# Two-layer convolution and neighbour fold: fold sum kept in PSUM, cover term on ScalarE, eight pair distances on TensorE, last clamp behind the selection logic

## What was changed

- The nine-product sum of a channel stays in PSUM: behind the last item of a channel, four f16 matmuls subtract the constant offset and two f32 matmuls add x. ScalarE copies the result to `act_a` (`summed`) in place of VectorE's `onto_x`.
- Five product buffers in place of four; the loops over the seven chunks of VectorE, ScalarE and TensorE are written out.
- Six of twelve items, in place of eight, have their high byte widened by ScalarE; the other six take two passes of VectorE.
- The cover term comes from ScalarE alone, as a linear function of x for each of 32 column groups (`covered`), 32 passes per layer over 540 elements at most; the TensorE matmuls against `all_nine` and the ScalarE copies of `inside` go.
- Eight pairs in place of six go by TensorE, three, two, two and one from channels 0 to 3. The small adds of their parts move from GpSimd to VectorE.
- The clamps of channels 0 and 1 come after sums 20 and 28 in place of 27 and 31, the signs are taken between the squares, and the clamp of channel 3 comes behind the selection logic.
- The stored factors lie by channel, and a gather names only the channels that it reads.

```diff
-NBUF = 4
+NBUF = 5
...
+LESS = (4624.0, 5780.0)
+assert P * sum(LESS) == OFFSET
...
-NAPART = 6
-APART, WHOLE = WHOLE[:NAPART], WHOLE[NAPART:]
+PE_PAIRS = (3, 2, 2, 1)
+NAPART = sum(PE_PAIRS)
+APART = [[job for job in WHOLE if job[1] == c][:PE_PAIRS[c]] for c in range(CG)]
+APART = [job for jobs in APART for job in jobs]
+WHOLE = [job for job in WHOLE if job not in APART]
...
-CLAMP_AT = {27: 0, 31: 1, 34: 2}
+CLAMP_AT = {20: 0, 28: 1, 34: 2}
...
+COVERS = [(g, max(EDGE, g * GW), min(W - EDGE, (g + 1) * GW)) for g in range(GN)]
...
+APART_READS = [max([0] + [n + 1 for n, job in enumerate(APART) if c in (job[1], job[4])]) for c in range(CG)]
...
-HIGH_ACT = [m for m in range(ITEMS) if m % K != K - 1]
+HIGH_ACT = [m for m in range(ITEMS) if m % 2]
...
-            eng.scalar_tensor_tensor(out=pt[:, m % NBUF, k0:k1 + 1, :], in0=wins, scalar=weight[:, j:j + 1], in1=f,
+            eng.scalar_tensor_tensor(out=pt[:, (t * ITEMS + m) % NBUF, k0:k1 + 1, :], in0=wins, scalar=weight[:, j:j + 1], in1=f,
...
-                    sp.dma_start(kept[L][:, c * FA:(c + 1) * FA], shared[:, c * FA:(c + 1) * FA]).then_inc(s_kept[c], 16)
+                    sp.dma_start(kept[L][c], shared[:, c * FA:(c + 1) * FA]).then_inc(s_kept[c], 16)
...
-                pool.wait_ge(s_part, APARTS * (L + 1))
-                link(pool.tensor_tensor(apart[:, :, 0:2], apart[:, :, 0:2], apart[:, :, 2:4], ALU.add))
-                for n, job in enumerate(APART):
-                    ins = pool.tensor_tensor(stat[:, job[0]:job[0] + 1], apart[:, n, 0:1], apart[:, n, 1:2], ALU.add)
-                ins.then_inc(s_apart, 1)
...
-                                            kept[L].rearrange("p (e o) -> (p e) o", o=1),
+                                            kept[L][0:LAST_C[j] + 1].rearrange("c p (e o) -> (c p e) o", o=1),
...
-                def inside(k):
-
-                    act.wait_ge(s_term, STEPS_PE * L + APARTS + k + 1)
-                    c, r = divmod(k, TERM_STEP)
-                    n = TERM_ROWS * TERM_BANKS
-                    to = xa[:, c, EDGE + r * n:EDGE + (r + 1) * n, EDGE:W - EDGE]
-                    src = banks[:, TERM_BANKS * (k % 2):TERM_BANKS * (k % 2 + 1), 0:TERM_ROWS * WI]
-                    act.activation(to.rearrange("p (b r) w -> p b r w", b=TERM_BANKS),
-                                   src.rearrange("p b (r w) -> p b r w", w=WI), ACT.Copy).then_inc(s_xterm, 1)
+                def covered(n):
+
+                    g, first, last = COVERS[n]
+                    rows = xa[:, :, EDGE:RA - EDGE, first:last]
+                    act.activation(rows, rows, ACT.Identity, scale=cover_by[:, g:g + 1],
+                                   bias=cover_less[:, g:g + 1]).then_inc(s_covered, 1)
...
-                    act.wait_ge(s_term, STEPS_PE * L + APARTS + TERM_STEP * (c + 1))
+                    act.wait_ge(s_apartmm, APARTS * L + PARTS * APART_READS[c])
...
+                act.wait_ge(s_by, L + 1)
                 edge(0)
-                square_apart(0)
-                square_apart(1)
-                edge(1)
-                square_apart(2)
-                square(0)
-                square_apart(3)
-                edge(2)
-                for k in range(4, APARTS):
+                covers = iter(range(len(COVERS)))
+                sign_at = {PARTS * max(APART_READS[:c + 1]) + 1: c for c in range(CG - 1)}
+                for k in range(APARTS):
                     square_apart(k)
-                    if k % PARTS == 1 and k // PARTS < CG:
-                        square(k // PARTS)
+                    if k in sign_at:
+                        sign(sign_at[k])
+                    elif k - 1 in sign_at:
+                        magnitude(sign_at[k - 1])
+                    else:
+                        for n in itertools.islice(covers, 2 if k % PARTS == 1 else 1):
+                            covered(n)
+                    if k in (2, 5):
+                        edge(k // 3 + 1)
+                    if k in (4, 6, 8, 10):
+                        square(k // 2 - 2)
                 for c in range(CG):
-                    for k in range(TERM_STEP):
-                        inside(TERM_STEP * c + k)
-                    sign(c)
-
-                def chunk(t):
+                    if PARTS * max(APART_READS[:c + 1]) + 1 >= APARTS:
+                        sign(c)
+                        magnitude(c)
+                        for n in itertools.islice(covers, 8):
+                            covered(n)
+                    elif PARTS * max(APART_READS[:c + 1]) + 2 >= APARTS:
+                        magnitude(c)
+                for n in covers:
+                    covered(n)
+
+                def summed(t, c):
+
+                    act.wait_ge(s_pe, t * ITEMS + (ITEMS * NCH * L + CRED_PE + K * (c + 1)))
+                    rows = act_a[:, bass.ds(t * CW + c * FA, CW)].rearrange("p (h e) -> p h e", h=2)
+                    act.activation(rows, banks[:, 2 * c:2 * c + 2, 0:HB], ACT.Copy).then_inc(s_xadd, 1)
+
+                def chunk(t, first_chunk):
                     for m in range(ITEMS):
-                        first, second = halves_of(m)
+                        c, rest = divmod(m - LAG - 4, K)
+                        if rest == 0 and (c >= 0 or not first_chunk):
+                            summed(t if c >= 0 else t - 1, c % CG)
+                        first, second = halves_of(t, m)
                         products_done(act, t, L, LAST_OF_M[m])
-                        act.activation(first.bitcast(I16), pt[:, m % NBUF].rearrange("p k e -> p (k e)"), ACT.Copy,
+                        act.activation(first.bitcast(I16), pt[:, (t * ITEMS + m) % NBUF].rearrange("p k e -> p (k e)"), ACT.Copy,
                                        bias=-0.5, scale=2.0).then_inc(s_q, 1)
                         if m in HIGH_ACT:
                             act.wait_ge(s_q, t * ITEMS + (ITEMS * NCH * L + m + 1))
                             act.activation(second.bitcast(F16), first.bitcast(I8)[:, 1::2], ACT.Copy,
                                            bias=BY + HIGH).then_inc(s_high, 1)
 
-                with act.Fori(0, NCH) as t:
-                    chunk(t)
+                for t in range(NCH):
+                    chunk(t, t == 0)
+                summed(NCH - 1, CG - 2)
+                summed(NCH - 1, CG - 1)
...
+                link(dve.tensor_scalar(cover_by[:, :], rstd_a[:, :], nine[:, 0:1], None, ALU.mult))
+                link(dve.tensor_tensor(cover_less[:, :], cover_by[:, :], less_a[:, :], ALU.mult))
+                dve.tensor_scalar(cover_by[:, :], cover_by[:, :], 1.0, None, ALU.add).then_inc(s_by, 1)
...
+                dve.wait_ge(s_part, APARTS * (L + 1))
+                link(dve.tensor_tensor(apart[:, :, 0:2], apart[:, :, 0:2], apart[:, :, 2:4], ALU.add))
+                for n, job in enumerate(APART):
+                    ins = dve.tensor_tensor(stat[:, job[0]:job[0] + 1], apart[:, n, 0:1], apart[:, n, 1:2], ALU.add)
+                ins.then_inc(s_apart, 1)
...
-                for c in range(len(CLAMP_AT), CG):
-                    clamp(c)
-                dve.wait_ge(s_clamp, CG * (L + 1))
...
+                for c in range(len(CLAMP_AT), CG):
+                    clamp(c)
+                dve.wait_ge(s_clamp, CG * (L + 1))
...
-                def onto_x(t, c):
-                    dve.wait_ge(s_pe, t * ITEMS + (ITEMS * NCH * L + CRED_PE + K * (c + 1)))
-                    rows = act_a[:, :].rearrange("p (c e) -> p c e", c=CG)[:, c, bass.ds(t * CW, CW)]\
-                        .rearrange("p (h e) -> p h e", h=2)
-
-                    dve.scalar_tensor_tensor(out=rows, in0=banks[:, 2 * c:2 * c + 2, 0:HB], scalar=-OFFSET, in1=rows,
-                                             op0=ALU.add, op1=ALU.add).then_inc(s_xadd, 1)
-
                 def finish(t, m, first):
 
                     if m >= LAG or not first:
                         floors(t if m >= LAG else t - 1, (m - LAG) % ITEMS)
-
-                    c, rest = divmod(m - LAG - 4, K)
-                    if rest == 0 and (c >= 0 or not first):
-                        onto_x(t if c >= 0 else t - 1, c % CG)
...
-                chunk(0, True)
-                with dve.Fori(1, NCH) as t:
-                    chunk(t, False)
+                dve.wait_ge(s_covered, len(COVERS) * (L + 1))
+                for t in range(NCH):
+                    chunk(t, t == 0)
                 for m in range(ITEMS - LAG, ITEMS):
                     floors(NCH - 1, m)
-                onto_x(NCH - 1, CG - 2)
-                onto_x(NCH - 1, CG - 1)
...
-                pe.wait_ge(s_part, APARTS * (L + 1))
-                with pe.Fori(0, CG // 2) as q:
-                    for k in range(2 * TERM_STEP):
-
-                        pe.wait_ge(s_xterm, q * (2 * TERM_STEP) + (CRED_TERM + TERMS * L + k - 1))
-                        for b in range(TERM_BANKS):
```

(94 more changed lines are left out.)

6 lines of the change are left out of this document (removed).

## The program it belongs to

```python
# _L1_conv_ref / _L3_conv_ref, feature = _gn(x); G = 16, K = 3, Cg = 4
slices = [feature[:, :, ki:ki + Hm, kj:kj + Wm] for ki in range(K) for kj in range(K)]
patches = jnp.stack(slices, axis=2)
motif = patches.reshape(B, G, Cg * 9, L).reshape(B, G, 9, Cg, L)
gram = jnp.einsum('bgjcl,bgjdl->bgjcd', motif, motif)
sq = jnp.einsum('bgjcl,bgjcl->bgjc', motif, motif)
d2 = sq[..., :, None] + sq[..., None, :] - 2.0 * gram
d2 = jnp.where(eye, jnp.inf, d2)
nn_idx = jnp.argmin(d2, axis=-1)
u_max = jnp.max(nn_idx, axis=-1)
c_max = jnp.sum(nn_idx == u_max[..., None], axis=-1).astype(feature.dtype)
motif_nn = jnp.take_along_axis(motif, u_max[..., None, None], axis=3)
term = jnp.floor(motif * motif_nn * c_max[..., None, None] / Cg)
out_ser = motif * batch_mask + term            # batch_mask is 0 for image 0
ser2 = out_ser.reshape(B, G, 9 * Cg, L).reshape(B, G, Cg, 9, Hm, Wm)
for k in range(K * K):                         # fold back, overlapping windows are added
    out = out.at[:, :, :, ki:ki + Hm, kj:kj + Wm].add(ser2[:, :, :, k])
# layer:  x = x + _L0_conv_ref(_gn(x), ...);  x = x + _L1_conv_ref(_gn(x))
```

## Where the time went without the edit

| | |
|---|---|
| time, median of 3 runs | 1333.76 us (1333.17 to 1335.61) |
| profiled execution, its own time | 1334.96 us |
| its span in the trace | 1333.2 us |
| VectorE busy | 1164.1 us (87%) |
| ScalarE busy | 815.7 us (61%) |
| TensorE matmul busy | 790.4 us (59%) |
| GpSimd busy | 475.3 us (36%) |
| stretch 520 to 620 us (fold, first layer) | VectorE 100.00, ScalarE 90.18, TensorE 58.64, GpSimd 50.09 us busy, granted clock 0.94 |
| stretch 200 to 267 us (pair sums, first layer) | VectorE 67.00, TensorE 61.62, ScalarE 28.47 us busy |
| ScalarE rounding pass, one | 1876 ns |
| VectorE `onto_x` pass, one | 839 / 850 / 858 ns (least, median, most), 56 of them |

### Its profile

One profiled execution on the slowest core, in us unless ns is written; L12 is line 12 of the kernel. 1 busy time (PEld: TensorE's weight loads), 2 busy tenths in 40 slices (PEclk: granted clock), 3 DMA queues, 4 the chain that ended last, 5 costly groups with the idle time before them and its releaser, 6 DMA issues.

```text
span 1333.2 us, 11570 instructions
## 1 busy us (share of the span) xinstructions
PE 790.4 (59%) x3126; PEld 408.7 (31%) x3126; DVE 1164.1 (87%) x1419; ACT 815.7 (61%) x645; POOL 475.3 (36%) x501
## 2 busy tenths in 40 slices
PE   0668099997055555655507752999950655555554
PEld 0223044443033333333303321444420333333332
DVE  5788799979699998999758887999796999989995
ACT  0452355356299987899513524652644998979993
POOL 2446240040154453455115443302203454435540
PEclk9989599999579998999858885999985899989997
DMA  7078500002333337334931883000133333453354
GB/s 297 0 216 227 131 0 0 0 37 126 147 86 98 91 106 197 93 106 110 332 116 50 212 239 74 0 1 0 73 145 115 90 96 95 129 161 107 94 145 111
DMA packets 22699, 148.40 MB, mean 111 GB/s; under 512 B 5776, under 2 KB 6672, under 8 KB 17808
## 3 DMA queue, kind: packets, MB, share of 16 engines
q1 hardware_dynamic: 12592, 96.02, 23.3%
q0 software_dynamic: 10080, 52.08, 13.5%
HBM read 90.68 MB, written 57.02 MB: 111 GB/s over the span
## 4 chain that ended last, share of the span: by engine, by line
DVE 35%; PE 26%; issue 15%; DMA 13%; ACT 6%; POOL 2%; DVEq 2%; SPq 0%; ACTq 0%; POOLq 0%
DVE work L386 11%; PE banks L1238 11%; PE banks L1202 8%; DMA work<-factors,where 7%; PE banks L1274 4%; DVE work L1027 4%; PE banks L1251 3%; DVE act_a L1134 3%; DVE work L1122 3%; DVE shared L1014 2%; DVE work L1126 2%; DVE shared L979 2%; DMA convolved<-shared 2%; ACT shared L781 2%; ACT work L779 2%
## 5 line engine op out<-in xcount | busy, mean ns | idle before, releaser
L386 DVE SCALAR_TENSOR_TENSOR work<-work,weight,shared 128x2016 f32<-128x2016 f32 (+2 forms) x252 | 398.9, 1610 | 40.2 <-POOL work L649 31.3
L636 POOL DMA_INDIRECT work<-factors,where x126 | 253.3, 2010 | 399.9 <-DVE work L386 242.0
L805 ACT ACTIVATE work<-work 128x2016 int16<-128x2016 f32 x168 | 315.0, 1876 | 100.1 <-DVE work L386 100.1
L1274 PE MATMUL banks<-work,by_half 128*128 128x336 f16 x1008 | 190.6, 330 | 293.5 <-DVE work L1122 171.7
L1027 DVE CUSTOM_DVE_ANT_1 work<-shared 128x4418 uint8<-128x4418 f32 (+2 forms) x56 | 266.9, 4821 | 0.1
L809 ACT ACTIVATE work<-work 128x2016 f16<-128x2016 int8 x112 | 211.1, 1884 | 3.6
L1274 PEld LDWEIGHTS banks<-work,by_half 128*128 128x128 f16 x1008 | 92.3, 104 | 386.1 <-DVE work L1122 204.5
L1274 PE MATMUL banks<-work,by 128*128 128x336 f16 x1008 | 184.7, 323 | 0.0
L1238 PE MATMUL banks<-shared,ident 128*128 128x470 f32 x240 | 111.8, 548 | 51.3 <-DVE shared L979 40.7
L1274 PEld LDWEIGHTS banks<-work,by 128*128 128x128 f16 x1008 | 104.2, 103 | 54.1
L589 POOL TENSOR_TENSOR shared<-shared,work 128x512 f32 (+1 forms) x72 | 92.0, 1281 | 76.8 <-DVE work L919 76.8
(11 more groups left out here) (160 smaller groups left out, 964.9 us busy)
## 6 DMA issues: line engine op xcount, KB each, us to landing
factors<-shared SPq DMA_DIRECT2D x8, 2352.0 KB, 7.0
convolved<-shared SPq DMA_DIRECT2D x4, 2560.0 KB, 7.5
shared<-in_x_dram SPq DMA_DIRECT2D x2, 4608.0 KB, 19.0
convolved<-shared SPq DMA_DIRECT2D x8, 1024.0 KB, 4.8
first_layer<-act_a SPq DMA_DIRECT2D x6, 1008.0 KB, 11.4
out_dram<-act_a SPq DMA_DIRECT2D x6, 1008.0 KB, 11.4
act_a<-convolved SPq DMA_DIRECT2D x4, 1176.0 KB, 10.2
act_a<-convolved SPq DMA_DIRECT2D x2, 2352.0 KB, 16.3
```

The source lines that it names most:

```text
L386: eng.scalar_tensor_tensor(out=pt[:, m % NBUF, k0:k1 + 1, :], in0=wins, scalar=weight[:, j:j + 1], in1=f, op0=ALU.mult, op1=ALU.mult).then ...
L636: pool.indirect_dma_start(nb[:, n % NSLOT, at:at + size], None, kept[L].rearrange("p (e o) -> (p e) o", o=1), IndirectOffsetOnAxis(where[: ...
L805: act.activation(first.bitcast(I16), pt[:, m % NBUF].rearrange("p k e -> p (k e)"), ACT.Copy, bias=-0.5, scale=2.0).then_inc(s_q, 1)
L1274: ins = pe.matmul(banks[:, 2 * c + h, 0:HB], lhs[:, :], part.bitcast(F16)[:, at:at + HB], start=(K * ki + k == 0 and lhs is by_half), stop ...
```

## Timing with the edit

The kernel now needs 4.4% less time.

The changed kernel takes 1274.68 us (1268.97 to 1285.02, 4 runs) against 1334.13 us: ratio 0.9562, 95% interval 0.9489 to 0.9635, so 59 us faster. The predicted 1258 us was 17 us too low; the range 1240 to 1280 held. The profiled execution took 1268.97 us with a span of 1267.1 us, 66.1 us under the span before.

What follows compares the result with a forecast made beforehand. VectorE was taken to bound fold and pair sums, ScalarE close behind. 1333.8 us less 28 (fold) and 44 (middle stage) gives 1262, with about 4 us less idle time 1258 us; range 1240 to 1280.

Steps and rivals of the forecast that it cites:

- the middle stage: Pair sums to first gathered rows: 24 us a layer expected, less about 2 us for ScalarE's signs; 44 us for both.
- The fold: Fourteen chunks: VectorE loses 3.38 us of additions and gains 1.36 us of byte passes in each, 28 us saved in all.
- less waiting: Fold: five buffers were to save about 4 us of the 7.1 us per 200 us that products wait.
- ScalarE's copy out of PSUM: Fold: ScalarE gains four copies a chunk at 0.8 us each and stays just under VectorE.
- The feared order of ScalarE: Fold: 56 copies each waiting 3 us for TensorE, 168 us less some 42 us slack, about 1380 us; slower had 0.04.
- Two sums fewer: Pair sums: two pairs fewer on VectorE save 2 x 4.82 us a layer.
- The waits of the first two clamps: Pair sums: earlier signs should save part of the wait at the first clamp, some 3 us a layer.
- The last clamp behind the logic: End of pair sums: logic runs during sign and magnitude, clamp falls into the gather wait; about 13 us a layer saved.
- the 3 us of losses: Pair sums: 2 us of small adds moved to VectorE, and about 2 us for ScalarE's signs between the squares.

## Looking back

### Why the prediction had the direction and the range, and missed two terms in the middle stage

The forecast was 76 us of gain; 59 us were measured between the medians and 66 us between the profiled executions.

**What made the kernel faster: VectorE, which sets the time in the fold and in the pair sums, has less to do in both, and the cover term no longer holds it up.** Three parts carry it, each measured by taking it back. With the additions onto x and the old share of byte passes back on VectorE the kernel took 1292.8 us, 23.0 us more than the changed one. With six pairs on TensorE in place of eight it took 1287.2 us, 17.4 us more (on another chip; 18.9 us if each is taken against the kernel before on its own chip). With six pairs, the cover term on TensorE and the signs taken behind all squares again, as they were before the change, it took 1304.7 us, another 17.5 us, and VectorE waited 8.5 us ahead of the first layer's clamps again, where it had not waited at all. Together they make 57.9 us. The fifth buffer and the written-out loops, which stayed when the additions were put back, go with the other 1.1 and 3.6 us in the fold stages of the two layers; they were not run by themselves. The fourth part, the last clamp behind the selection logic, carries nothing: with it ahead of the logic again the kernel took 1269.0 us against 1269.8 us.

**The fold: right.** The prediction took 3.38 us of additions off each of fourteen chunks and put 1.36 us of byte passes on, 28 us in all, and 4 us for less waiting. From first to last product the layers went from 290.7 and 290.6 us to 275.7 and 274.7 us, 30.9 us together. Undoing the exchange of work alone lengthened them by 13.0 and 12.1 us, 25.1 us in all. The less waiting is on TensorE: VectorE's waits for it ahead of a product, 4.3 and 4.6 us a layer, are gone, while those for GpSimd behind the first product stay (11.0 us in the first layer before, 11.9 us now). ScalarE's copy out of PSUM was put at 0.8 us and takes 0.71 us. The feared order of ScalarE, which would have it stand before each copy until TensorE is done, did not come: in each layer only one copy waits, 3.8 us, and it is the last one, where nothing is left to overlap it. It starts 10.6 us behind the last product, where VectorE's last addition started 8.3 us behind it. That fits the 2.1 us by which the end behind the last product grew, a term that the prediction did not have.

**Two sums fewer: right.** 2 x 4.82 us a layer were forecast, 19.3 us for both; with the two sums back on VectorE the kernel took 17.4 us more.

**The waits of the first two clamps: right in kind, too small in size.** The prediction saw hardly any idle time of VectorE in the pair sums, which holds from 200 to 267 us only, and gave the waits 3 us a layer. The trace before had 8.27 us ahead of the clamp of channel 0 and 1.11 us ahead of channel 1, 9.4 us together, in this timeline of VectorE:

```profile
278.50 4.75 DVE L1027 CUSTOM_DVE_ANT_1 work<-shared 128x4418 uint8<-128x4418 f32 x1
291.53 5.06 DVE L1014 SCALAR_TENSOR_TENSOR shared<-shared,work 128x4704 f32<-128x4704 f32 x1 [8.27 <-ACT shared L781]
...
307.34 5.06 DVE L1014 SCALAR_TENSOR_TENSOR shared<-shared,work 128x4704 f32<-128x4704 f32 x1 [1.11 <-ACT shared L781]
```

ScalarE took the first sign at 283.23 us there, behind the first three steps of the cover term on TensorE, which started only at 267.7 us, when the pair differences and their squares were through. In the changed kernel it takes that sign at 230.19 us. Both the two fewer sums and these waits were open to a sum from the rows: 9.4 + 9.4 = 18.8 us, and the sums of the first layer end 19.0 us earlier (the first sign behind them is at 322.68 us in place of 341.67 us).

**The last clamp behind the logic: the step that failed.** The prediction took the 13.4 us from the last sum to the end of the last clamp off the path and let the clamp "fall into the wait for the first gathered rows". Two things eat it up. First, 4.3 us of small work that was hidden behind ScalarE's sign and magnitude (sums of parts, copies into the table, TensorE's sum over the halves) now stand between the last sum and the logic, so the selection result is 9.1 us earlier by this and not 13.4. Second, the wait for the gathered rows is not free time in which a clamp costs nothing. From the selection result to the first product it was 5.7 us and is 15.4 us, 9.7 us more. The gather's issue on GpSimd takes 5.54 us in place of 1.20 while VectorE clamps, which is 4.3 us. The store that the clamp releases runs beside the gather, which is some 5 us: with that store held until the first rows had landed, they were there 2.7 us behind the issue in place of 8.1. 9.1 us won and 9.7 us lost leave nothing, and with the clamp ahead of the logic again the kernel took 1269.0 us against 1269.8 us.

So the middle stage was forecast at 22 us a layer and gave 18.5 and 19.0 us. A move taken too high by 13 us is made good by half by a wait taken too small by 6.4 us; the 3 us of losses that the prediction took off, 2 for the small adds and 1 for the order of ScalarE's work, make up most of the rest, as the sums end earlier by the whole 19.0 us and the small adds are already in the 4.3 us. That the time fell into the range is in part luck: had the first two waits been the 3 us of the prediction, the kernel would have taken some 13 us more (an estimate, 6.4 us in each of two layers), about 1287 us, outside the range. The other part of the distance to 1274.68 us is the spread: three of eight executions of the changed kernel took 1278.7 to 1285.1 us and five took 1268.3 to 1270.4 us, while the kernel before stays within 2.7 us on that chip. The two traces of the changed kernel are from the lower group and agree stage by stage; no run here shows what the upper group does differently.

The slow issue has the form that the Trainium skill describes (SBUF — State Buffer, "Who interferes with whom"): a VectorE instruction with two SBUF inputs contends with a GpSimd instruction that reads SBUF, and the port pair that they share is an exclusive lock. The trace agrees as far as it goes: the clamp has two SBUF inputs, starts 0.57 us ahead of the gather's issue, which reads its places from SBUF, and the issue ends 1.05 us behind the clamp in this layer. Which part of the issue the clamp holds up, no run separates.

For the late landing the Trainium skill (DMA: Bandwidth & Descriptors, "Queues, rings and completion order") has a rule that fits: a transfer's semaphore increment lands only after every earlier write of that DMA engine, across its queues. The trace agrees: the store, issued at 336.78 us, lands 8.6 us later at 345.4 us, and the gather issued beside it is seen at 345.86 us. The runs show that the store delays the gather; whether by this ordering or by the engines' share was not tried.

### What to carry to other kernels

When an operation is moved "into a wait", ask what that operation does to the thing waited for: here the clamp held up the issue of the gather and released a store beside its transfer, and nothing was won. Add up all waits of one kind ahead of the limiting engine in the stage, with their rows, before pricing a change that removes their cause; the largest term here stood in the timeline as 8.27 and 1.11 us. Work on the limiting engine that stays busy all through a stage is priced well by durations: 2.02 us a chunk were forecast, and 1.8 us measured (25.1 us over fourteen chunks).

### What the runs showed of the hardware

- The issue of a layer's first gather by GpSimd took 1.05 to 1.20 us with the clamp ahead of it, and 5.53 to 5.54 us when the clamp, a 5.06 us VectorE pass over two SBUF operands, had started 0.45 to 0.57 us ahead of the issue. This was so in both layers of all six traces with the clamp behind the logic.
- A 2352 KB store issued 1.0 us ahead of the end of a gather's issue put the arrival of the gathered rows from 2.7 us to 8.1 us behind that end (from 2.9 to 8.2 us in the second layer, with the store issued 0.9 us ahead).
